# 32x32 transposes on VectorE around a convolution, and a second layer's preparation spread over the last units of the first

### Which function is being tuned?

```
h   = einsum('boi,bih->boh', mix(cond), x) + bias(cond)       # layer 1: mixing of the 32 rows
x   = x + (silu(h @ gate) * (h @ up)) @ down                  # 512 -> 1792 -> 512, 4-bit codes with scales
h   = conv1d(x, weight, 9 taps, 4 groups) + ctx[:, :, None] + bias   # layer 2: along the 512 columns
out = x + h @ kernel + bias + B_eff(A_eff h) + B_s(A_s h)     # A_eff, B_eff: one LoRA of 16 for each batch,
                                                              # A_eff = einsum('bn,nri->bri', gate, A)
```

### What does the change do?

The turns to and from the convolution leave TensorE: VectorE transposes 32x32 blocks of a 128x512 piece in SBUF, with the rows of the weights laid out anew so that such blocks are enough. The low half after the turn goes to GpSimd, and the context sum goes to ScalarE in four pieces of 128 columns. The second layer's tiles get fixed steps: at step v one turn, one split, one convolution, one context sum, one turn back, each for a group one later than the next stage, from unit 45 (LoRA) and unit 48 (turn) of 56 on, and steps go on to v = 74. The gating of LoRA A takes four matmuls of 64 columns for each of 4 phases where it took four of 256, summed over 128 rows each time. The kernel matrix is loaded and split in four pieces. The other edits move buffers, permute columns to match and rename.

```diff
-WOVEN = {UNITS - 2: 2, UNITS - 1: 3, UNITS: 3}
-LORA_A_AT, LORA_B_AT = (1, 2), (4, 6)
+LORA_A_AT, LORA_B_AT = UNITS - 11, UNITS - 6
+TURN_AT = UNITS - 8
+SPLIT_AT = TURN_AT + 1
+CONV_AT = TURN_AT + 2
+CTX_AT = TURN_AT + 3
+BACK_AT = TURN_AT + 4
+KERNEL_AT = (UNITS - 4, UNITS - 2, UNITS - 1, UNITS)
+AX_AT = UNITS + 1
+LIN_AT = UNITS + 2
+STEPS = LIN_AT + TB * H // P + 1
...
-def second_layer():
+def second_layer(v):
 
...
-            add("dve", "ax", q // 4 - 1)
+    if 0 <= v - LORA_A_AT < PH:
+        out.append((("lora_a", v - LORA_A_AT), "dve2"))
+    if 0 <= v - LORA_B_AT < 2:
+        out.append((("lora_b", v - LORA_B_AT), "dve2"))
+    if 0 <= v - LIN_AT < TB * C:
+        out.append((("lin", *divmod(v - LIN_AT, C)), "dve2"))
+    if 0 <= v - CONV_AT < NQ:
+        out.append((("conv", v - CONV_AT), "act2"))
+    if v >= AX_AT and (v - AX_AT) % C == 0 and (v - AX_AT) // C < TB:
+        out.append((("ax", (v - AX_AT) // C), "dve2"))
     return out
...
-            def turn(q):
-
-                t = claim("turn", q)
-                tb = q * QB // BB
-                pe.wait_ge(added, (tb + 1) * IT * POOLED)
-                is_freed(pe, "down", (tb + 1) * IT - 1, C - 1)
-                for j in range(QB):
-                    last = pe.transpose(t[:, j * P:(j + 1) * P],
-                                        resid[:, q * QB + j, :, :].rearrange("p k o -> p (k o)"), ident)
-                last.then_inc(filled, 1)
...
             def convolve(q):
                 t = claim("conv", q)
                 if q == 0:
                     pe.wait_ge(conv_lo, 1)
-                is_freed(pe, "turn", q)
+                pe.wait_ge(turn_lo, q + 1)
                 n = 0
...
-            def turn_back(q):
-
-                t = claim("back", q)
-                is_freed(pe, "conv", q)
-                for j in range(QB):
-                    last = pe.transpose(t[:, j * P:(j + 1) * P], cout[:, q % 2, j, :], ident)
-                last.then_inc(filled, 1)
...
-                    last = pe.matmul(t[:, 0:GB * R], la_f[:, n, k * P:(k + 1) * P], gsel(n),
-                                     start=(n == 0), stop=(n == 3))
+                    part_of_rank = t[:, 0:GB * R].rearrange("p (g a r) -> p g a r", g=GB, a=4)[:, :, n, :]
+                    last = pe.matmul(part_of_rank, la_f[:, n, k * P:(k + 1) * P], gsel_a, start=True, stop=True)
                 last.then_inc(filled, 1)
...
             def turned_hi(q):
-                is_filled(act, "turn", q)
+                act.wait_ge(turn_done, q + 1)
                 if q == 0:
                     act.wait_ge(pads, 1)
+                if q >= 2:
+                    is_filled(act, "conv", q - 2)
                 act.activation(cin[:, q % 2, 0, :, 1:1 + P],
-                               bank("turn", q).rearrange("p (b m) -> p b m", b=QB), ACT.Copy)\
-                   .then_inc(turn_hi, 1)
+                               turned.rearrange("p (b m) -> p b m", b=QB), ACT.Copy).then_inc(turn_hi, 1)
...
             def back_in_hi(q):
-                is_filled(act, "back", q)
-                act.activation(lin_in[:, (q // 4) % 2, 0, (q % 4) * QB:(q % 4 + 1) * QB, :, :],
-                               bank("back", q).rearrange("p (b k o) -> p b k o", b=QB, k=PH), ACT.Copy)\
+                tb = q // 4
+                act.wait_ge(back_done, q + 1)
+                if q % 4 == 0 and tb == 1:
+                    is_filled(act, "up", UNITS - 1, G - 1)
+                if q % 4 == 0 and tb >= 2:
+                    is_filled(act, "lin", tb - 2, C - 1)
+                act.activation(lin_in[:, tb % 2, 0, :, (q % 4) * QB:(q % 4 + 1) * QB, :],
+                               backs[q % 2].rearrange("p (b k o) -> p k b o", b=QB, k=PH), ACT.Copy)\
                    .then_inc(back_hi, 1)
...
+            def add_ctx(q):
+
+                is_filled(act, "conv", q)
+                if q >= 2:
+                    act.wait_ge(back_done, q - 1)
+                for b in range(QB):
+                    n = q * QB + b
+                    last = act.activation(couts[q % 2][:, b * P:(b + 1) * P], bank("conv", q)[:, b * P:(b + 1) * P],
+                                          ACT.Identity, bias=ctxb[:, n:n + 1])
+                last.then_inc(freed["act2"], 1)
...
+            def kernel_hi(k):
+                act.wait_ge(k_rest_in[k - 1] if k else k_in, 16)
+                if k == 0:
+                    is_filled(act, "up", UNITS - 5, G - 1)
+                act.activation(kr[:, 0, k].rearrange("p c m -> p (c m)"), k_f(k), ACT.Copy).then_inc(k_hi, 1)
...
+            def second_layer_first(v):
+
+                if at_step(v, LORA_A_AT + 1, PH):
+                    lora_a_hi(v - LORA_A_AT - 1)
+                if at_step(v, LORA_B_AT + 1, 2):
+                    lora_b_hi(v - LORA_B_AT - 1)
+                if ax_step(v - 1) is not None:
+                    lora_down_hi(ax_step(v - 1))
+                if at_step(v, CTX_AT, NQ):
+                    add_ctx(v - CTX_AT)
+
+            def second_layer_last(v):
+
+                if at_step(v, SPLIT_AT, NQ):
+                    turned_hi(v - SPLIT_AT)
+                if v in KERNEL_AT:
+                    kernel_hi(KERNEL_AT.index(v))
+                if v == LORA_A_AT + 1:
+                    act.wait_ge(shared_in, 32)
+                    act.activation(ar[:, 0, :, :, 64:96], sha_f.unsqueeze(2).to_broadcast([P, PH, TB, R]),
+                                   ACT.Copy).then_inc(sh_hi, 1)
+                if v == LORA_B_AT + 4:
+                    act.activation(br[64:96, 0, :, :, :].rearrange("p t c m -> p t (c m)"),
+                                   shb_f.unsqueeze(1).to_broadcast([R, TB, H]), ACT.Copy).then_inc(sh_hi, 1)
+                if at_step(v, BACK_AT, NQ):
+                    back_in_hi(v - BACK_AT)
...
-            for u in range(UNITS + 1):
+            for u in range(STEPS):
                 tb, it = divmod(u, IT)
+                second_layer_first(u)
...
+            def turned_lo(q):
+                pool.wait_ge(turn_hi, q + 1)
+                pool.tensor_tensor(cin[:, q % 2, 1, :, 1:1 + P], turned.rearrange("p (b m) -> p b m", b=QB),
+                                   cin[:, q % 2, 0, :, 1:1 + P], ALU.subtract).then_inc(turn_lo, 1)
+
+            def kernel_lo(k):
+                pool.wait_ge(k_hi, k + 1)
+                pool.tensor_tensor(kr[:, 1, k].rearrange("p c m -> p (c m)"), k_f(k),
+                                   kr[:, 0, k].rearrange("p c m -> p (c m)"), ALU.subtract).then_inc(k_lo, 1)
...
+            def shared_a_lo():
+                pool.wait_ge(sh_hi, 1)
+                pool.tensor_tensor(ar[:, 1, :, :, 64:96], sha_f.unsqueeze(2).to_broadcast([P, PH, TB, R]),
+                                   ar[:, 0, :, :, 64:96], ALU.subtract).then_inc(sh_lo, 1)
+
+            for u in range(STEPS):
                 tb, it = divmod(u, IT)
                 if tb + 1 < TB and it in (MIX_AT - 2, MIX_AT):
                     pool.wait_ge(added, (u - LAG) * POOLED)
@@ -805,34 +847,22 @@
                     pool.wait_ge(ab_lo, tb + 2)
                 if 1 <= u <= UNITS:
                     product(u - 1)
-                if u >= LAG:
+                if LAG <= u < UNITS + LAG:
                     add_down(u - LAG, 0)
+                if at_step(u, SPLIT_AT, NQ):
...
                 if 1 <= u <= UNITS:
                     product_lo(u - 1)
-                if u >= LAG:
+                if LAG <= u < UNITS + LAG:
...
+                if u == LORA_A_AT + 2:
+                    shared_a_lo()
+                if u - 1 in KERNEL_AT:
+                    kernel_lo(KERNEL_AT.index(u - 1))
+                if u in (UNITS, UNITS + 1):
+                    pool.wait_ge(added, (u - LAG + 1) * POOLED)
+                    pool.wait_ge(k_lo, PH - 1 if u == UNITS else PH)
+                    lora_pads(u - UNITS)
...
+            def turn(q):
+                tb = q * QB // BB
+                dve.wait_ge(added, (tb + 1) * IT * POOLED)
+                is_freed(dve, "down", (tb + 1) * IT - 1, C - 1)
+                dve.wait_ge(turn_lo, q)
+                dve.transpose(turned, resid[:, q * QB:(q + 1) * QB, :, :].rearrange("p b k o -> p (b k o)"))\
+                   .then_inc(turn_done, 1)
+
+            def turn_back(q):
+                is_freed(dve, "conv", q)
+                if q >= 2:
+                    dve.wait_ge(back_lo, q - 1)
+                if q == 1:
+                    is_filled(dve, "lora_b", 1)
+                dve.transpose(backs[q % 2], couts[q % 2]).then_inc(back_done, 1)
+
+            def back_in_lo(q):
+                dve.wait_ge(back_hi, q + 1)
+                rows = slice((q % 4) * QB, (q % 4 + 1) * QB)
+                dve.tensor_tensor(lin_in[:, (q // 4) % 2, 1, :, rows, :],
+                                  backs[q % 2].rearrange("p (b k o) -> p k b o", b=QB, k=PH),
```

(193 more changed lines are left out.)

136 lines of the change are left out of this document (31 added, 105 removed).

### Where does the old version spend its time?

The page is one execution under the profiler, slowest core; times in us unless marked ns, Lnnn a source line. Parts: engine busy times, 40 slices in busy tenths (PEclk is TensorE's granted clock), DMA queues, the critical chain, the costliest instruction groups (busy, mean ns, idle before and its releaser), DMA issues.

```text
span 492.8 us, 6894 instructions
## 1 busy us (share of the span) xinstructions
PE 477.1 (97%) x2165; PEld 385.8 (78%) x2165; DVE 388.4 (79%) x592; ACT 269.6 (55%) x472; POOL 323.9 (66%) x262
## 2 busy tenths in 40 slices
PE   4799999999999999999999999999999999999997
PEld 3678888878887888887788888888788777887875
DVE  3499999989999889999898999999965443543331
ACT  4567787656657665666766656666646321312110
POOL 1878897669999878999977999999859200000000
PEclk9999999999999999999999999999999999999999
DMA  8464553340000001000003000000002010010112
GB/s 324 152 213 130 170 171 109 150 170 2 1 1 1 2 7 80 0 2 0 0 3 132 40 0 1 1 2 1 2 27 85 1 43 33 32 44 22 44 46 82
DMA packets 10691, 28.64 MB, mean 58 GB/s; under 512 B 1184, under 2 KB 1312, under 8 KB 9248
## 3 DMA queue, kind: packets, MB, share of 16 engines
q1 hardware_dynamic: 10512, 27.95, 15.9%
q10 hardware_dynamic: 144, 0.26, 0.1%
HBM read 24.01 MB, written 4.19 MB: 57 GB/s over the span
## 4 chain that ended last, share of the span: by engine, by line
PE 90%; POOL 4%; issue 2%; DVE 2%; ACT 1%; DMA 1%; ACTq 0%; POOLq 0%; DVEq 0%
PE psum L408 37%; PE psum L420 19%; PE psum L500 9%; PE psum L443 7%; PE psum L395 3%; PE psum L509 2%; PE psum L488 2%; PE psum L381 2%; PE psum L453 1%; PE psum L463 1%; PE psum L473 1%; PE psum L431 1%; POOL hid L780 1%; POOL acc L774 1%; PE psum L393 1%
## 5 line engine op out<-in xcount | busy, mean ns | idle before, releaser
L408 PE MATMUL psum<-mixed,wgu 128*128 128x512 f32 x896 | 245.4, 392 | 0.2 <-DVE wgu L899 0.2
L869 DVE SCALAR_TENSOR_TENSOR acc<-psum,kc,acc 128x512 f32<-128x512 f32 x336 | 234.7, 743 | 3.3 <-PE psum L408 2.6
L408 PEld LDWEIGHTS psum<-mixed,wgu 128*128 128x128 f32 x896 | 166.9, 188 | 36.0 <-DVE wgu L899 0.6
L792 POOL TENSOR_TENSOR resid<-resid,part 128x512 f32<-128x512 f32 x112 | 145.0, 1294 | 5.0 <-ACT part L608 4.9
L420 PE MATMUL psum<-hid,wd 128*128 128x512 f32 x448 | 138.0, 392 | 1.4 <-POOL hid L780 1.4
L596 ACT ACTIVATE acc<-psum,kc 128x512 f32<-128x512 f32 x112 | 76.6, 684 | 79.4 <-PE psum L408 73.2
L774 POOL TENSOR_TENSOR acc<-acc 128x512 f32<-128x512 f32 x56 | 73.3, 1310 | 42.2 <-ACT acc L586 41.2
L420 PEld LDWEIGHTS psum<-hid,wd 128*128 128x128 f32 x448 | 83.5, 188 | 21.1 <-DVE acc L869 3.2
L880 DVE SCALAR_TENSOR_TENSOR resid<-psum,kc,resid 128x512 f32<-128x512 f32 x112 | 82.9, 742 | 1.2 <-PE psum L420 1.2
L608 ACT ACTIVATE part<-psum,kc 128x512 f32<-128x512 f32 x112 | 76.1, 680 | 1.6 <-PE psum L420 1.5
L780 POOL TENSOR_TENSOR hid<-acc,hid 128x512 fp32r<-128x512 f32 x56 | 72.5, 1295 | 0.7 <-ACT hid L601 0.7
(11 more groups left out here) (105 smaller groups left out, 337.8 us busy)
## 6 DMA issues: line engine op xcount, KB each, us to landing
load<-codes SPq DMA_DIRECT2D x22, 256.0 KB, 3.4
resid<-codes SPq DMA_DIRECT2D x20, 256.0 KB, 2.9
load<-x_rows SPq DMA_DIRECT2D x4, 1024.0 KB, 6.1
resid<-x_phase SPq DMA_DIRECT2D x4, 1024.0 KB, 5.0
out<-part SPq DMA_DIRECT2D x16, 256.0 KB, 2.0
load<-k_raw SPq DMA_DIRECT2D x1, 1024.0 KB, 4.8
load<-lora_a SPq DMA_DIRECT2D x1, 1024.0 KB, 6.9
load<-lora_b SPq DMA_DIRECT2D x1, 1024.0 KB, 4.7
```

The source lines that it names most:

```text
L408: last = pe.matmul(t, wgu_v[:, it, kind, g, :], mixed_v[:, tb % 2, half, g, :], start=(half == 0), stop=(half == 1))
L792: pool.tensor_tensor(r, r, part[:, n % 3, :].rearrange("p (b o) -> p b o", b=BB), ALU.add).then_inc(added, 1)
L869: dve.scalar_tensor_tensor(a, bank(name, u, g), sgu[:, u % IT, kind, g:g + 1], a, ALU.mult, ALU.add).then_inc(freed["dve"], 1)
```

### What were the times without the change?

| what | before |
|---|---|
| time, median of 3 | 494.44 us (494.41 to 494.78) |
| profiled execution | 494.52 us, span 492.8 us |
| TensorE matmul (PE) busy | 477.1 us, 97% |
| VectorE (DVE) busy | 388.4 us, 79% |
| GpSimd (POOL) busy | 323.9 us, 66% |
| ScalarE (ACT) busy | 269.6 us, 55% |
| chain that ended last | PE 90%, POOL 4%, issue 2%, DVE 2%, ACT 1%, DMA 1% |

### What was predicted before the run?

The prediction took TensorE to set the time from the end of the first layer on. About 22 us of gains against 7 us of stalls gave 494.4 - 22 + 7 = 479 us, 8 times in 10 between 472 and 489 us.

### What happened to the run time?

Run time stayed within half a per cent, down by 0.43%.

| | before | after |
|---|---|---|
| time, median | 494.70 us (494.41 to 494.78, 5 runs) | 492.48 us (492.37 to 492.54, 5 runs) |
| ratio of after to before | | 0.9957, 95% interval 0.9947 to 0.9968 |
| profiled execution, its span | 494.52 us, 492.8 us | 492.53 us, 490.7 us |
| TensorE matmul busy | 477.1 us | 463.7 us |
| VectorE, GpSimd, ScalarE busy | 388.4, 323.9, 269.6 us | 391.3, 340.6, 285.3 us |

The change is 2.2 us faster, where 15 us were forecast. The work did leave TensorE. From the groups of instructions of after, 290 us to the end (out<-in, partitions x elements, count, then busy us, mean ns, idle before): there are no transposes on TensorE any more, the gating is 32 matmuls of 64 columns, and VectorE has the two transposes and the low half after the turn back.

The account below looks back on a forecast made before the run.

Parts of the forecast that it names:

- 14.1 for the transposes: Turns to and from the convolution on TensorE: 16 of each at 0.44 us leave its path, 14.1 us gained.
- 3.5 for the narrower gating: Gating of LoRA A on TensorE: 6.9 us in all, half stays for the weight loads, 3.5 us go.
- a wait before the second layer: Chain off TensorE from 348.55 to 353.71 us, 5.2 us; weaving steps in earlier should close most of it.
- 7 us for stalls: Loss charged against the gain, for slower woven steps and the passage out of the last unit, 7 us in all.
- the queue on GpSimd: Low half of the hidden product queues behind the turn's low half, which waits for the end of ScalarE's step.
- the woven steps: Second-layer steps woven into units run slower than plain units: 0.5 us of stall for each of about 10.
- the passage out of the last unit: Stall charged where the last unit ends: 2 to 3 us.
- Balanced totals: In a woven step, 2.12 us of TensorE convolution against at most 2.1 us of added VectorE operations: nearly balanced.
- VectorE as the limit: Theory B of the follow-up experiments: VectorE, with its new operations, is the limit; no chance given.
- strongest way to the other side: One buffer between turn and split chains VectorE, ScalarE and GpSimd: some 13 steps lose 2 us each, 26 us, giving 498 us.

### Why was the prediction wrong?

The prediction took 22 us off TensorE (14.1 for the transposes, 3.5 for the narrower gating, the rest for a wait before the second layer), charged 7 us for stalls, and came to 479 us (472 to 489); measured were 492.48 us after 494.70. The direction was right, and the size was missed by 13 us. Two steps failed: 5.2 us were counted as a gain where TensorE had no hole to fill, and stalls that were charged with 7 us came to about 15 us.

**Main cause.** About 17.6 us of TensorE's work went, and about 15.4 us came back (17.6 - 2.2), mostly as stops of TensorE behind the queues of its helpers, GpSimd and VectorE. In the kernel before, TensorE stopped for 0.2 us between 285 and 420 us; in the kernel after it stopped eight times there, for 10.9 us: 7.6 us behind the low half of the hidden product on GpSimd, 2.5 us behind VectorE's low half of the second gating, 0.8 us behind the low half for the LoRA sum. With the unit's low half merely put ahead of the turned group's on GpSimd the kernel took 488.53 us; with VectorE's gating halves also moved ahead of the step's first sum, 485.67 us. These two changes of order, with all the work left in place, gave back 6.8 of the 15.4 us, and that much is shown.

The rest is an account from the trace, which no run isolates. A half clock after the last unit cost TensorE some 2.2 us on 17 matmuls (3.55 us instead of 1.85, 2.59 instead of 2.12); part of it may be hidden, since the chain that ended last runs there through GpSimd and VectorE, up to 407.40 us. And a stop costs more than it lasts: three matmuls of the LoRA sum take 0.98 us behind a stop and 0.69 us in a row of others, so that eight stops add some 2.3 us, an estimate. 10.9 + 2.2 + 2.3 = 15.4 us; smaller terms on both sides are left out, as three stops after 420 us (0.7 us) and the linear part, whose twelve matmuls take 2.77 instead of 2.84 us. The stop of 3.3 us that is left after the last unit was removed by no run.

**The work taken off TensorE, 14.1 and 3.5 us: right.** With the narrower gating alone in the kernel before, the gating's chain time fell from 3.46 to 1.73 us for two phases, as estimated, and the kernel took 491.74 us, 2.8 us less. The transposes are gone from TensorE: from one group's linear part to the next, the chain of the kernel before takes 6.53 us (422.70 to 429.23 us), that of the kernel after 5.60 us (436.20 to 441.80 us), where 0.88 us less were forecast. On VectorE the two transposes take 0.71 and 0.68 us, about the 0.7 us assumed; the low half after the turn back takes 0.87 us in the mean and up to 1.69 us.

**The 5.2 us before the second layer: wrong reading.** The prediction took the 5.2 us in which the chain of waits of the kernel before ran through VectorE (348.55 to 353.71 us) for time in which TensorE could be given work. The chain follows back what released the last instruction; in that stretch TensorE was ahead and running, with 0.20 us idle. There was no hole to fill. Without this term the same sum gives 494.4 - 17.6 + 7 = 483.8 us, inside the range.

**The charge of 7 us for stalls: mechanism right in part, size half.** The prediction named the queue on GpSimd, where the low half of the hidden product stands behind the low half of the turn. For the woven steps it charged 5 us. Their stops last 5.8 us: 2.8 us behind that queue, 2.5 us behind the second gating on VectorE, which it did not name, and 0.6 us before the first turn, where GpSimd's product took 2.54 instead of 1.30 us beside VectorE's work on the gates. For the passage out of the last unit it charged 2 to 3 us; there one stop is 4.3 us, a second 0.8 us, and the half clock adds about 2.2 us, 7.3 us in all. What each stop costs beyond its length had no place in the sum. Balanced totals hid the queue: GpSimd was free often enough, but had a kernel piece of 1.75 us ahead of the last unit's product, which began 2.4 us late (389.05 instead of 386.7 us; 0.6 us of this behind a residual sum).

**VectorE as the limit: not borne out for the transposes.** With 15 of 16 parts of both transposes left out the kernel took 491.98 us, 0.5 us less, and TensorE's waits behind GpSimd stayed at 7.6 us. The prediction's strongest way to the other side was another: the one buffer between turn and split would chain the three helpers and cost 26 us. VectorE did wait up to 4.15 us for that buffer, and the 26 us did not come; but no run gave the turn a second buffer, so what the chain costs after the last unit stays open.

**Two reliefs of GpSimd did not add up.** With the unit's low half first on GpSimd the kernel took 488.53 us, with the kernel matrix's low half on VectorE instead of GpSimd 489.57 us, and with both 490.94 us (one of four runs: 487.85 us). In the profiled run with both, the last kernel piece came late on VectorE and held TensorE for 3.7 us.

### What carries over to other kernels?

Before a gap in the chain is counted as a gain, look at the bottleneck engine's own timeline: a chain that runs through VectorE doesn't say that TensorE stood. When side work is woven into steps that are already full, put in each helper's queue what the bottleneck needs next ahead of what it needs a step later: here two such swaps, without any work removed, were worth 6.8 us, three times the whole change. Try the parts of a change alone: the narrower gating by itself (491.74 us) was as good as the whole (492.48 us).

### What did the runs show of the hardware?

**VectorE and GpSimd held each other up where VectorE read two tensors in SBUF.** In the kernel after, VectorE's low half after the turn back reads two tensors in SBUF. It took 0.65 us at the shortest and up to 1.69 us beside a GpSimd operation; GpSimd's kernel pieces took 1.29 to 3.33 us, the longest beside a VectorE subtraction of 3.12 us. VectorE's transposes, which read one tensor, stayed between 0.67 and 0.72 us. From the views by line (shortest, median and longest in ns), and from the timelines of the two engines:

```profile
L947 DVE TENSOR_TENSOR mixed<-load,mixed x16: 651/682/1692, 362.2 to 464.0; 128x512 fp32r<-128x512 f32 x16
L821 POOL TENSOR_TENSOR wgu<-load,wgu x4: 1292/1752/3327, 370.5 to 404.0; 128x512 fp32r<-128x512 f32 x4
```

```profile
394.83 3.12 DVE L968 TENSOR_TENSOR wd<-load,wd 32x2048 fp32r<-32x2048 f32 x1
...
395.77 3.33 POOL L821 TENSOR_TENSOR wgu<-load,wgu 128x512 fp32r<-128x512 f32 x1
```

In the kernel before, the same low half after the turn back read one operand from PSUM and took 0.68 to 0.69 us in all 16 groups. The same stands ahead of TensorE's stop of 0.6 us at 296 us, which no run isolates: while VectorE multiplied out the gates, both operands in SBUF, GpSimd's product of that unit took 2.54 us, where the one before it took 1.30 us (VectorE's timeline, then GpSimd's).

```profile
291.61 0.69 DVE L922 TENSOR_TENSOR agg<-kc 128x512 f32<-128x512 f32 x1
...
291.52 2.54 POOL L793 TENSOR_TENSOR acc<-acc 128x512 f32<-128x512 f32 x1 [0.38 <-ACT acc L577]
```

So work that moves from PSUM to SBUF carries a price that its own duration doesn't show. The Trainium skill, page "SBUF — State Buffer", section "Who interferes with whom", says that a VectorE instruction with two SBUF inputs contends with a GpSimd instruction that reads SBUF, and that which one is held depends on the order of issue; by that rule, the trace agrees: GpSimd was held from 395.77 us by an operation begun at 394.83 us, and VectorE in other places (1.69 us where 0.65 us is the shortest).

**The clock fell in a single stop.** The granted clock was 1.00 before the last unit's end, 2.4 GHz, and fell to half, 1.2 GHz, while TensorE stood for 4.28 us after the last unit; from 399 to 406 us it read 0.98 again. In the kernel before, without such a stop, it stayed at 1.00 there. With both the order changed and the kernel matrix's low half on VectorE it fell later, in the stop of 3.73 us, and nine matmuls behind it started over 3.64 us instead of 2.1 us.
